# A three-branch decoder layer in fp32: cross softmax's sum shared by GpSimd and VectorE, LayerNorm's epsilon on ScalarE, and a new order of setup and steps

**Profile.** How to read it: one execution, slowest core, us unless ns; L and a number is a source line. 1 busy time by engine, 2 the same in 40 slices (tenths; PEclk the granted TensorE clock), 3 DMA queues, 4 the chain that set the end, 5 groups by cost and what they waited for, 6 DMA issues and landing times.

```text
span 986.0 us, 45696 instructions
## 1 busy us (share of the span) xinstructions
PE 936.9 (95%) x18882; PEld 846.4 (86%) x18882; DVE 879.4 (89%) x1476; ACT 715.2 (73%) x1542; POOL 805.6 (82%) x967
## 2 busy tenths in 40 slices
PE   1799999999999999999999999999999999999975
PEld 1788888899899899989989998999999899989863
DVE  1789999989999999999999999999999999999862
ACT  2167777778778777877787787778778777877773
POOL 1567888888898889888888988898898889888764
PEclk9899999999999999999999999999999999999996
DMA  3444334334333433443343334334343433433300
GB/s 121 102 100 101 88 82 99 88 80 101 89 92 86 106 81 86 100 95 89 82 106 82 90 94 100 86 80 106 85 93 88 106 80 84 102 93 88 86 16 15
DMA packets 64403, 87.45 MB, mean 89 GB/s; under 512 B 13536, under 2 KB 47456, under 8 KB 64352
## 3 DMA queue, kind: packets, MB, share of 16 engines
q1 hardware_dynamic: 64352, 86.73, 37.2%
HBM read 15.37 MB, written 4.19 MB: 20 GB/s over the span
## 4 chain that ended last, share of the span: by engine, by line
PE 90%; DMA 2%; SPq 2%; POOL 2%; issue 2%; ACT 1%; DVE 1%; POOLq 0%; ACTq 0%; DVEq 0%
PE slot L342 23%; PE bank L383 11%; PE slot L407 11%; PE slot L391 6%; PE slot L376 6%; PE slot L367 6%; PE slot L400 5%; PE slot L348 3%; PE slot L349 3%; PE slot L350 3%; PE bank L476 3%; PE slot L357 2%; PE bank L416 2%; PE bank L434 2%; PE bank L465 1%
## 5 line engine op out<-in xcount | busy, mean ns | idle before, releaser
L342 PE MATMUL slot<-xnT,w_qk 128*128 128x128 f32 x2048 | 243.7, 278 | 3.6 <-ACT v L584 3.1
L342 PEld LDWEIGHTS slot<-xnT,w_qk 128*128 128x128 f32 x2048 | 238.1, 195 | 4.8 <-ACT v L584 3.9
L823 POOL TENSOR_TENSOR cprobs<-cexps,cinv 128x1024 f32<-128x1024 f32 x64 | 121.8, 1903 | 68.5 <-DVE cinv L660 65.1
L781 POOL TENSOR_TENSOR qT<-q_cos,q_swap 128x1024 f32<-128x1024 f32 x64 | 152.0, 2376 | 9.5 <-DMA q_swap<-q_sin 7.3
L798 POOL TENSOR_TENSOR kT<-k_cos,k_swap 128x1024 f32<-128x1024 f32 x64 | 151.7, 2371 | 0.7 <-DMA k_swap<-k_sin 0.7
L787 POOL TENSOR_TENSOR probs<-exps,pinv 128x1024 f32<-128x1024 f32 x64 | 122.1, 1907 | 12.7 <-DVE pinv L690 12.7
L383 PE MATMUL bank<-wo,oT 128*128 128x128 f32 x1024 | 124.8, 275 | 0.0
L383 PEld LDWEIGHTS bank<-wo,oT 128*128 128x128 f32 x1024 | 119.4, 192 | 0.0
L771 POOL TENSOR_TENSOR rstd<-veps,neg_half 128x1 f32<-128x1 f32 x192 | 105.6, 550 | 15.0
L594 ACT ACTIVATE ck_j<-bank,cbk_j,jmask 128x128 f32<-128x128 f32 x256 | 97.0, 467 | 0.0
L570 ACT COPY oT<-slot 128x1024 f32<-128x1024 f32 x64 | 64.9, 1014 | 34.2 <-PE slot L376 34.2
(11 more groups left out here) (92 smaller groups left out, 2287.3 us busy)
## 6 DMA issues: line engine op xcount, KB each, us to landing
q_swap<-q_sin SPq DMA_DIRECT2D x256, 128.0 KB, 2.4
k_swap<-k_sin SPq DMA_DIRECT2D x256, 128.0 KB, 2.3
x_in<-in_x SPq DMA_DIRECT2D x64, 64.0 KB, 1.7
x_res<-in_x SPq DMA_DIRECT2D x64, 64.0 KB, 1.9
ctxT<-in_ctx_t SPq DMA_DIRECT2D x64, 64.0 KB, 1.8
out_y<-y SPq DMA_DIRECT2D x64, 64.0 KB, 1.8
w_qk<-in_w_k SPq DMA_DIRECT2D x1, 512.0 KB, 3.9
w_qk<-in_w_q SPq DMA_DIRECT2D x1, 512.0 KB, 3.8
```

The costliest lines, as they stand in the source:

```text
L342: last = mm(cols, w[:, pair * P:(pair + 1) * P], xT[:], start=True, stop=True)
L781: tt(qT[:], q_cos[:], q_swap[:], ALU.add).then_inc(g_q, 1)
L823: tt(cprobs[:], cexps[:], for_heads(cinv, SEQ), ALU.mult).then_inc(g_cprobs, 1)
```

**Timings so far.**

| | before |
|---|---|
| median of 3 runs | 988.0 us |
| profiled execution, its own time | 987.84 us |
| its span in the profile | 986.0 us |
| TensorE busy (matmul) | 936.9 us (95%), 18882 instructions |
| VectorE busy | 879.4 us (89%) |
| ScalarE busy | 715.2 us (73%) |
| GpSimd busy | 805.6 us (82%) |
| DMA, mean | 89 GB/s |
| granted TensorE clock, mean | 0.988 |

**Task.**

```python
x = x + attn(layernorm(x), W_qkv, W_out)            # 16 heads of 64, rotary, causal mask
x = x + xattn(layernorm(x), ctx, Wq..bo)            # 16 heads of 8, keys and values from ctx
x = x + ffn(layernorm(x), weights, scale, bias)

def layernorm(x): return (x - mean(x)) / sqrt(var(x) + 1e-5)
def attn(x):
    q, k, v = split(x @ W_qkv); q, k = rotary(q), rotary(k)
    return (softmax(mask(q @ k.T / 8)) @ v) @ W_out
def xattn(q, c):
    return (softmax((q@Wq.T+bq) @ (c@Wk.T+bk).T * 8**-0.5) @ (c@Wv.T+bv)) @ Wo.T + bo
def ffn(x): return clip(x @ sign(weights).T * scale + bias, -100, 100)
```

**Patch.** The row sum of the cross softmax, one reduction of 128x1024 on VectorE, becomes an addition of the two 32-column halves of each head on GpSimd (128x512 into `chalf`) and a reduction of 128x512 on VectorE. LayerNorm's `var + eps` moves from GpSimd to ScalarE. The setup is no longer a block ahead of the first steps: all engines run the common step function from step -1, and each preparing instruction stands inside the step in front of its first user. w_q is loaded before w_k, tile 1 of x before w_v, and later tiles of x three tiles ahead. The waits for `rest_in` at the head of the steps go to the first users. The order of the stages in a step and their sharing of PSUM are new on every engine; TensorE's matmuls are the same in number and shape. The diff, cut to its core (the reordered stages that are only moved are left out):

```diff
+        chalf = sb("chalf", [P, H, SEQ // 2])
...
-        C_PROBS_T, C_ATTEND, SCORES = range(3)
-        in_slot0 = [(7, a_cpT), (7, a_coT), (3, d_sub)]
-        c_probs_t_psum = c_attend_psum = scores_psum = slot[0]
-        V, Q, PROBS_T, ATTEND = range(4)
-        in_slot1 = [(3, a_v), (2, d_q), (4, a_pT), (4, a_oT)]
-        v_psum = q_psum = probs_t_psum = attend_psum = slot[1]
+        SCORES, C_PROBS_T, Q = range(3)
+        in_slot0 = [(2, d_sub), (5, a_cpT), (0, d_q)]
+        scores_psum = c_probs_t_psum = q_psum = slot[0]
+        PROBS_T, ATTEND, V, C_ATTEND = range(4)
+        in_slot1 = [(3, a_pT), (3, a_oT), (1, a_v), (5, a_coT)]
+        probs_t_psum = attend_psum = v_psum = c_attend_psum = slot[1]
         K, C_SCORES = range(2)
-        in_slot2 = [(2, d_k), (5, d_csub)]
+        in_slot2 = [(1, d_k), (4, d_csub)]
         k_psum = c_scores_psum = slot[2]
-        X2_T, OUT, FFN, X1_T, C_Q = range(5)
-        in_bank0 = [(9, a_x2T), (5, d_x1), (9, a_f), (5, a_x1T), (5, a_cq)]
-        x2_psum = out_psum = ffn_psum = x1_psum = c_q_psum = bank[0]
-        X_T, C_K, C_V, C_OUT = range(4)
-        in_bank1 = [(2, a_xT), (5, a_ck), (6, a_cv), (7, d_x2)]
-        x_psum = c_k_psum = c_v_psum = c_out_psum = bank[1]
+        C_V, X_T, X2_T, OUT, FFN = range(5)
+        in_bank0 = [(5, a_cv), (0, a_xT), (7, a_x2T), (3, d_x1), (7, a_f)]
+        c_v_psum = x_psum = x2_psum = out_psum = ffn_psum = bank[0]
+        X1_T, C_Q, C_OUT, C_K = range(4)
+        in_bank1 = [(4, a_x1T), (4, a_cq), (6, d_x2), (3, a_ck)]
+        x1_psum = c_q_psum = c_out_psum = c_k_psum = bank[1]
 
         def read_out(held, me, s):
...
-            sp.dma_start(w_qk[1][:], w_k).then_inc(w_in[1], 16)
+            sp.dma_start(w_qk[0][:], w_q).then_inc(w_in[0], 16)
             for table in range(2):
                 for twice in range(2):
                     sp.dma_start(rope_raw[:, table, twice, :], rope_in[table][0:SEQ, :]).then_inc(rope_loaded, 16)
-            sp.dma_start(w_qk[0][:], w_q).then_inc(w_in[0], 16)
+            sp.dma_start(w_qk[1][:], w_k).then_inc(w_in[1], 16)
+            sp.dma_start(x_in[1][:], x[P:2 * P, :]).then_inc(x_loaded[1], 16)
             sp.dma_start(w_v[:], w_v_in).then_inc(w_in[2], 16)
...
             def step(s):
-                tx = Tile(s.base, s.off + 2)
-                t2, t3, t5, t10 = (s.tile(stage) for stage in (2, 3, 5, 10))
...
+                t0, t3, t4, t5, t10 = (s.tile(stage) for stage in (0, 3, 4, 5, 10))
+                if t3.exists():
+                    sp.wait_ge(d_qsin, t3.n + 1)
+                    if not t3.looped:
+                        if t3.exists(1):
+                            sp.wait_ge(g_q, t3.n)
+                    sp.sem_inc(s_to_q)
+                    swap(q_swap, q_sin, q_swapped)
+                if t5.exists():
+                    if t5.exists(2):
+                        sp.wait_ge(t_cv, t5.n - 1)
                     sp.sem_inc(s_to_c)
                     sp.dma_start(ctxT[t5.par][:], ctx_t[:, bass.ds(t5.n * P, P)]).then_inc(ctx_loaded[t5.par], 16)
+                if t4.exists():
+                    sp.sem_inc(s_to_ldx2)
+                    sp.dma_start(x_res[t4.par][:], x[bass.ds(t4.n * P, P), :]).then_inc(res_loaded[t4.par], 16)
+                if t0.exists() and t0.exists(2):
+                    if t0.exists(2):
+                        sp.wait_ge(a_xn[0], t0.n - 1)
+                    sp.sem_inc(s_to_ldx)
+                    sp.dma_start(x_in[t0.par][:], x[bass.ds(t0.n * P, P), :]).then_inc(x_loaded[t0.par], 16)
...
-            step(Step(-1))
-            for i in range(3):
-                sp.wait_ge(w_in[i], 16)
+
             for dst, src in rest_loads:
                 sp.dma_start(dst, src).then_inc(rest_in, 16)
-            step(Step(0))
             run(sp, step)
             for t in (Tile(NT - 2, 0), Tile(NT - 1, 0)):
...
                 return last
...
-            pe.wait_ge(rope_loaded, 4 * 16)
-            for table in range(2):
-                last = transpose(bank[0][:, table * SEQ:(table + 1) * SEQ],
-                                 rope_raw[:, table, :, :].rearrange("p a d -> p (a d)"), ident[0:SEQ, 0:SEQ])
-            last.then_inc(rope_turned, 1)
-            step(Step(-1))
-            step(Step(0))
+                if t0.exists():
+                    if not t0.looped:
...
+                        pe.wait_ge(*read_out(in_bank0, X_T, s))
+                        pe.wait_ge(a_xn[0], t0.n + 1)
+                    transpose(x_psum[:, 0:P], xn[:], ident[:]).then_inc(t_xT, 1)
+                    if not t0.exists(1):
+                        pe.wait_ge(rope_loaded, 4 * 16)
+                        for table in range(2):
+                            last = transpose(bank[1][:, table * SEQ:(table + 1) * SEQ],
+                                             rope_raw[:, table, :, :].rearrange("p a d -> p (a d)"), ident[0:SEQ, 0:SEQ])
+                        last.then_inc(rope_turned, 1)
...
+                    mm(c_k_psum[:, 0:P], cwk[:], ctxT[t3.par][:], start=True, stop=True).then_inc(t_ck, 1)
+                if t0.exists():
+                    pe.wait_ge(*read_out(in_slot0, Q, s))
+                    if not t0.looped:
+                        pe.wait_ge(a_xT, t0.n + 1)
+                    if not t0.exists(1):
+                        pe.wait_ge(w_in[0], 16)
+                    projection_t(q_psum, w_qk[0], xnT[t0.par]).then_inc(t_q, 1)
...
+                        act.wait_ge(a_nb[0], t1.n + 1)
+                    nc.scalar.activation(xn[:], x_in[t1.par][:], ACT.Identity, bias=shift[0][:], scale=rstd[0][:]).then_inc(a_xn[0], 1)
+                if t0.exists():
+                    if not t0.exists(1):
+                        act.wait_ge(pool_setup, 1)
+                    act.wait_ge(d_mv[0], t0.n + 1)
+                    nc.scalar.activation(veps[0][:], mv[0][:, 1:2], ACT.Identity, bias=eps[:]).then_inc(a_ve[0], 1)
...
-                    copy(x2nT[:], x2_psum[:, 0:P]).then_inc(a_x2T, 1)
                 if t1.exists():
                     act.wait_ge(t_xT, t1.n + 1)
                     copy(xnT[t1.par][:], x_psum[:, 0:P])
                     copy(xnT_hi[t1.par][:], x_psum[:, 0:P]).then_inc(a_xT, 1)
+                    if not t1.exists(1):
+                        act.wait_ge(w_in[2], 16)
+                        copy(wv_hi[:], w_v[:]).then_inc(act_setup, 1)
+                        act.wait_ge(mask_loaded, 16)
+                        act.wait_ge(ident_loaded, 16)
+                        copy(ident_bf[:], ident[:])
+                        copy(mask_bf[:], mask[:]).then_inc(act_setup, 1)
...
-            act.wait_ge(rope_turned, 1)
-            copy(rope_c[:], bank[0][:, 0:SEQ])
-            copy(rope_s[:], bank[0][:, SEQ:2 * SEQ]).then_inc(rope_ready, 1)
-            step(Step(-1))
-            act.wait_ge(w_in[2], 16)
-            copy(wv_hi[:], w_v[:]).then_inc(act_setup, 1)
-            copy(ident_bf[:], ident[:])
-            act.wait_ge(mask_loaded, 16)
-            copy(mask_bf[:], mask[:]).then_inc(act_setup, 1)
-            step(Step(0))
-            act.wait_ge(rest_in, ALL_REST)
...
+                if t7.exists():
+                    if not t7.exists(1):
+                        act.wait_ge(pool_setup, 1)
+                    act.wait_ge(d_mv[2], t7.n + 1)
+                    nc.scalar.activation(veps[2][:], mv[2][:, 1:2], ACT.Identity, bias=eps[:]).then_inc(a_ve[2], 1)
+
             run(act, step)
...
                     if not t4.exists(1):
+                        dve.wait_ge(rest_in, ALL_REST)
+                        ts(fw[:], fw_raw[:], 0.0, 2.0, ALU.is_ge, ALU.mult).then_inc(fw_doubled, 1)
+                        tt(cbk_j[:], cbk[:].broadcast_to([P, GROUP]), jmask[:], ALU.mult).then_inc(cbk_ready, 1)
+                        dve.wait_ge(fw_doubled, 1)
+                        nc.vector.scalar_tensor_tensor(fw[:], fw[:], 1.0, fscale[:], ALU.subtract, ALU.mult).then_inc(dve_setup, 1)
...
+                    reduce(nmean[0][:], mv[0][:, 0:1], AX_X, ALU.add, negate=True).then_inc(d_nm[0], 1)
+                    if not t1.exists(1):
+                        dve.wait_ge(rope_turned, 1)
+                        nc.vector.tensor_copy(rope_c[:], bank[1][:, 0:SEQ])
+                        nc.vector.tensor_copy(rope_s[:], bank[1][:, SEQ:2 * SEQ]).then_inc(rope_ready, 1)
...
+                if t6.exists():
+                    dve.wait_ge(g_chalf, t6.n + 1)
+                    reduce(csum[:], chalf[:], AX_X, ALU.add).then_inc(d_csum, 1)
...
+                    if not t2.exists(1):
+                        dve.wait_ge(act_setup, 1)
+                        tt(wv_lo[:], w_v[:], wv_hi[:].bitcast(F32), ALU.subtract).then_inc(dve_setup, 1)
+                if t6.exists():
+                    dve.wait_ge(d_csum, t6.n + 1)
+                    nc.vector.reciprocal(cinv[:], csum[:]).then_inc(d_cinv, 1)
...
-                    reduce(csum[:], cexps[:], AX_X, ALU.add).then_inc(d_csum, 1)
-
```

(181 more changed lines are left out.)

412 lines of the change are left out of this document (132 added, 280 removed).

**After the run.** New time over old: 1.015, so slower.

The changed kernel takes 1003.1 us (median of 4 runs, 1000.34 to 1004.6) against 988.1 us for the kernel before in the same session. The ratio is 1.015, with a 95% interval of 1.0132 to 1.0169, so it is slower by 15 us. 975 us was forecast. The profiled execution took 1004.6 us.

What follows compares the result with a forecast made beforehand. TensorE was taken to bound the loop at 14.3 us a tile, unchanged. 988.0 less 13.5 us in the fill gives 974.5, plus half a microsecond at the end 975 us, range 968 to 985 us.

Steps and rivals of the forecast that it cites:

- a gain of 13.5 us in the fill of the pipeline: Pipeline fill: tile 0 no longer waits for w_v and the small loads, so first scores come 13.5 us sooner.
- a loop that stays as it is: Loop: TensorE's matmuls are unchanged and no other engine reaches the limit, so it stays at 14.3 us a tile.
- the rest of the fill: Fill after the first scores: claimed to stay as tight as before, so the 13.5 us are kept.
- 0.5 us for the end: End of the kernel: as many stages for the last tile, half a microsecond more for cross softmax's longer chain.
- the busy time of each engine per tile: Loop: GpSimd 12.5 to 13.1 us, VectorE 13.6 to 13.0, ScalarE 11.0 plus under 1; GpSimd below 14.3.
- the first projection at 7 us and the first scores at 23: Fill: projection needs only w_q, near 7 us; scores follow k's swap near 23 us, before 21.27 and 36.47.
- The other side: Loop: GpSimd waits on its new order's inputs, TensorE too; 0.3 us a tile, 19 us, 994 us; slower: chance 0.06.

**Why the prediction was wrong.**

The change was forecast at 975 us, by a gain of 13.5 us in the fill of the pipeline and a loop that stays as it is. It came out at 1003.1 us against 988.1.

**The main cause: the rest of the fill does not stay as tight as before.** That it would was the step of the forecast that failed; no reason was given for it. The sum of the cross softmax now waits for GpSimd's half addition. That stands right behind kT, the rotary sum of k, which waits for the DMA swap of k. The swap is issued behind the swap of q and three loads on one queue, and the swap of q waits for its input q_sin, which stands behind the sum on VectorE. The ring is closed. It takes 14.4 us when nothing is late, no less than the 14.3 us that TensorE needs for a tile, so it has no slack. In the first twelve tiles single issues last up to 2.0 us instead of 0.3 to 0.6 and the swap of k lands up to 3.8 us after its last issue starts instead of 2.4, and each of these is added to the time and never made up; turns of 14.6 to 17.3 us come of it. From the first to the thirteenth tile's row maximum (of the self-attention scores, on VectorE) the changed kernel takes 184.1 us, the one before 171.9. With the three loads issued behind k's swap and nothing else changed, this stretch takes 169.1 us and the kernel 987.8 us. With the sum whole on VectorE and all other parts of the change in place, it takes 169.6 us and the kernel 989.0 us. Either cut opens the ring, and either takes back 14 to 15 of the 15 us. The first leaves all of GpSimd's work in place, so it is the ring and not GpSimd's load.

**Without the ring the forecast gain is still not there.** The kernel with the loads moved stands at the time of the kernel before and not at 975 us. It is 6.8 us ahead at the first row maximum and gains 2.8 us more by the thirteenth, and loses 3.8 us in the loop and 7.7 us from tile 60 to the end. The forecast had a larger start, an equal loop and 0.5 us for the end.

**Busy time was the wrong test.** The forecast took the busy time of each engine per tile, 13.1 us for GpSimd, compared it with 14.3, and saw room. The measured 614.39 us in 670 (13.2 us a tile) agrees. A sum of busy time sees neither the order on an engine nor a ring through four of them. The Trainium skill, in PSUM — Partial Sum Buffer, section "Engine vs sequencer instructions", says that the queues of ScalarE, VectorE and GpSimd are strict first in, first out. By that rule q_sin could not pass the waiting sum, and the trace agrees: the sum waited 19.7 us in ten tiles for the half addition, with q_sin behind it.

**The gain at the start was there, but smaller.** The forecast put the first projection at 7 us and the first scores at 23, 13.5 us sooner. They came at 12.25 and 28.09 us (21.27 and 36.47 before), 8.4 us sooner. Timeline of the changed kernel:

```profile
8.82 0.29 DVE L715 BATCH_NORM_STATS2 stats<-x_in 128x6 f32<-128x128 f32 x1 [5.62 <-DMA x_in<-in_x]
9.03 0.14 DVE L717 TENSOR_REDUCE nmean<-mv 128x1 f32<-128x1 f32 x1
...
12.25 5.30 PE L338 MATMUL slot<-xnT,w_qk 128*128 128x128 f32 x32 [1.23 <-issue]
...
12.95 0.34 SPq L311 DMA_DIRECT2D x_in<-in_x  x1
...
15.82 0.29 DVE L715 BATCH_NORM_STATS2 stats<-x_in 128x6 f32<-128x128 f32 x1 [4.32 <-DMA x_in<-in_x]
...
16.51 1.23 DVE L647 TENSOR_TENSOR q_sin<-slot,rope_s 128x1024 f32<-128x1024 f32 x1
```

VectorE takes the statistics of tile 1 ahead of the mean of tile 0, and those of tile 2 ahead of its q_sin. Tile 1's x lands at 8.8 us. Tile 2's is issued behind the thirteen small loads and lands at 15.8, and q_sin starts at 16.5. The forecast had followed tile 0 alone. In the kernel with the loads moved, the mean of tile 0 put first brought the first projection to 10.0 us, and the time stayed, at 988.3 us against 987.8.

**The loop did not stay at 14.3 us.** It takes 692.4 us for 48 tiles where it took 688.0, or 14.42 us a tile. Every second tile has 0.2 us more, and in every second tile TensorE's weight load stands still for 0.28 us ahead of k's projection, which now comes first in its step, at the loop's turn. Cutting TensorE's step at another place took that idle time away, but two tiles came only from 28.84 to 28.76 us, of 28.64 before, and the kernel stayed at 1002.5 us. There the sum waited for the half addition in all of 39 tiles (42.6 us): the ring, 28.76 us for two turns, had taken over. With the loads moved the sum doesn't wait in the loop and two tiles take 28.82 us. So TensorE's turn is the likely cause of the loop's loss, with the ring close behind it; both cures together were not tried.

**The end was priced at 0.5 us and cost 8.8.** In the last tiles little overlaps, and each instruction between the statistics and the normalised rows counts. The new order on ScalarE puts four instructions of ck_j there (timeline):

```profile
972.25 0.29 ACT L534 ACTIVATE veps<-mv,eps 128x1 f32<-128x1 f32 x1 [0.27 <-DVE mv L702]
972.45 1.48 ACT L540 ACTIVATE ck_j<-bank,cbk_j,jmask 128x128 f32<-128x128 f32 x4
973.82 0.30 ACT L552 ACTIVATE shift<-nmean,rstd 128x1 f32<-128x1 f32 x1
```

They take 1.5 us between epsilon and shift, in two of the last tiles on the chain that ended last. The half addition is on it as well, with 1.3 us. TensorE waits between its matmuls there (it is busy 6.70 us of the ten from 940 to 950), and the granted clock falls (window):

```profile
960.00:970.00 10.00, 8.86 (x111) 7.23 (x112) 1.88 (x3) 5.05 (x13) 4.97 (x7) 0.66 0.05 15
```

0.66 from 960 to 970 us, a mix of the levels of 2.4 and 1.2 GHz. At that distance from its own end, from 940 to 960 us, the kernel before had 1.00. How the 8.8 us divide was not tried.

**The other side had been seen, and its form was wrong.** It was priced as GpSimd waiting in the loop, 0.3 us a tile, 994 us. It did wait on its inputs, but in the fill, and for a DMA: 21.2 us in ten tiles for k's swap, of which 12 us came to be added to the time.

**The split sum had no room in the old order either.** Alone in the kernel before, it made 1020.8 us. By that run's trace GpSimd then works 13.8 us a tile and waits 0.79 us for the sum's reciprocal, and the loop takes 14.9 us a tile. In the changed kernel the loop takes 14.42 with the same half addition, and without the epsilon's additions on GpSimd. The Trainium skill, in GPSIMD Engine Reference, section 3.1, puts elementwise additions on GpSimd at about twice VectorE's time. The trace agrees as far as it goes: kT, an addition of 128x1024 on GpSimd, takes 2366 ns, and k_cos, a product of that size on VectorE, 1213 ns. The split spent 1270 ns of GpSimd to save 1209 - 686 = 523 ns on VectorE, an engine whose relief the step didn't need.

**What to carry to other kernels.**

When an operation moves to another engine in a software pipeline, don't stop at the busy time of each engine: follow the new wait once round, through the fixed order of every engine and DMA queue, until it comes back to the same instruction of the next tile, and compare that ring with the step of the limiting engine. A ring as long as that step, here 14.4 us against 14.3, costs far more than the difference: it has no slack, so it hands every late landing and issue on, and here that cost 12 us in twelve tiles. Look for the cheapest link, which was here the order of the issues on one queue: loads with a tile of slack belong behind the transfer that someone waits for.

**What was not expected of the hardware.**

- The ring costs 1 us a tile in the unrolled first tiles and next to nothing in the loop, though its links are the same. In the changed kernel 14 of 125 issues on the queue last over 0.7 us from 60 to 230 us, up to 2.0 us, and none of 557 from 230 to 900 us; k's swap took 3.8 us from the start of its last issue to its landing at 105.39 us, where 2.4 is usual. The kernel before has such issues too (12 of 139), and its time doesn't show them. Why they are slower there is open. The sum still waits in the loop (10.1 us in all from 230 to 500 us) and no longer from 500 us on.
- The kernel with the sum whole on VectorE spreads from 984.63 to 994.86 us over ten runs, and the one before from 985.42 to 989.88 over nineteen.
- With the split sum in the kernel before, additions of one column that were placed badly on ScalarE (0.3 us each) made the kernel 1.3753 times as long, 20.5 us a tile.
